# A four-layer graph network on one core: the first layer's logits and the eight-head reciprocals sent through DRAM, the head product in thirds

**Trace summary.** One profiled execution on the slowest core, in us unless ns is written; L12 is line 12 of the kernel. 1 busy time (PEld: TensorE's weight loads), 2 busy tenths in 40 slices (PEclk: granted clock), 3 DMA queues, 4 the chain that ended last, 5 costly groups with the idle time before them and its releaser, 6 DMA issues.

```text
span 2600.1 us, 64265 instructions
## 1 busy us (share of the span) xinstructions
PE 2509.9 (97%) x21569; PEld 2313.4 (89%) x21569; DVE 2204.7 (85%) x8352; ACT 2107.7 (81%) x5836; POOL 1307.7 (50%) x2279
## 2 busy tenths in 40 slices
PE   4899999999999999999999999999999999999985
PEld 3789999999999999999999999999999999999864
DVE  5588888888888888888888888888888888988874
ACT  3788888888888888888888888888888888888853
POOL 4545555555455455455455455555545545545431
PEclk9999999999999999999999999999999999999987
DMA  4000000000000000000000000000000000000000
GB/s 135 1 2 16 12 18 18 10 18 18 10 18 18 10 18 18 10 18 18 9 18 18 14 14 18 17 11 18 18 10 18 18 10 18 18 9 14 9 9 13
DMA packets 41287, 44.29 MB, mean 17 GB/s; under 512 B 2816, under 2 KB 40448, under 8 KB 40832
## 3 DMA queue, kind: packets, MB, share of 16 engines
q1 hardware_dynamic: 40816, 39.14, 4.7%
q10 hardware_dynamic: 144, 1.05, 0.1%
HBM read 23.40 MB, written 16.78 MB: 15 GB/s over the span
## 4 chain that ended last, share of the span: by engine, by line
PE 92%; ACT 2%; DVE 2%; issue 2%; POOL 1%; SPq 1%; DMA 0%; DVEq 0%; ACTq 0%; POOLq 0%
PE pA L1119 15%; PE pB L1226 14%; PE pB L1119 10%; PE pB L1193 9%; PE pE L1119 7%; PE pC L1119 7%; PE pF L1347 4%; PE pF L1119 3%; PE pF L1360 2%; PE pA L1334 2%; PE pE L1110 2%; PE pE L1425 2%; PE pC L1269 2%; PE pA L1186 2%; PE pE L1410 1%
## 5 line engine op out<-in xcount | busy, mean ns | idle before, releaser
L707 ACT ACTIVATE F_s_t<-F_s_t,F_m 128x128 f32<-128x128 f32 x1024 | 318.9, 396 | 0.0
L496 POOL TENSOR_TENSOR C_hid_low<-C_hid_t,C_hid_high 128x512 fp32r<-128x512 f32 x64 | 83.5, 1304 | 452.9 <-ACT C_hid_high L573 452.9
L1226 PE MATMUL pB<-wout_high,B_h_high 128*128 128x258 f32 x1024 | 307.5, 300 | 1.7 <-DVE B_h_low L926 1.0
L1226 PE MATMUL pB<-wout_low,B_h_high 128*128 128x258 f32 x1024 | 290.5, 284 | 0.0
L1226 PE MATMUL pB<-wout_high,B_h_low 128*128 128x258 f32 x1024 | 289.2, 282 | 0.0
L1193 PE MATMUL pB<-probs,whs 128*128 128x128 f32 x2048 | 279.6, 280 | 1.9 <-ACT wh L647 1.1
L1193 PEld LDWEIGHTS pB<-probs,whs 128*128 128x128 f32 x2048 | 251.0, 193 | 3.5 <-issue 3.0
L1119 PE MATMUL pA<-wh_high,A_hT_high 128*128 128x512 f32 x512 | 224.2, 438 | 5.1 <-POOL wh_low L398 5.1
L490 POOL TENSOR_TENSOR B_h_low<-B_e,B_h_high 128x512 fp32r<-128x512 f32 x128 | 164.3, 1284 | 89.0 <-ACT B_h_high L640 89.0
L1226 PEld LDWEIGHTS pB<-wout_high,B_h_high 128*128 128x128 f32 x1024 | 193.8, 189 | 10.3 <-DVE B_h_low L926 1.6
L1119 PE MATMUL pA<-wh_low,A_hT_high 128*128 128x512 f32 x512 | 202.8, 396 | 0.0
(11 more groups left out here) (269 smaller groups left out, 9789.2 us busy)
## 6 DMA issues: line engine op xcount, KB each, us to landing
xs<-in_x SPq DMA_DIRECT2D x64, 256.0 KB, 2.7
out_x<-xs SPq DMA_DIRECT2D x64, 256.0 KB, 2.1
probs<-in_a_heads ACTq DMA_DIRECT2D x1, 1024.0 KB, 5.4
...
```

What stands on the lines that cost most here:

```text
L707: last = act.activation(F_s_t[:, s, h, :], F_s_t[:, s, h, :], ACT.Exp, scale=-1.0, bias=F_m[:, s, h:h + 1])
L1226: last = pe.matmul(pB[:, 0, 0:D + 2], a, w[:, k, :], start=(k == 0 and i == 0), stop=(k == KH - 1 and i == 2))
```

**Starting point.**

| what | before |
|---|---|
| time, median of 3 runs | 2607.35 us (2604.97 to 2607.88) |
| span of the profiled execution | 2600.1 us |
| TensorE (PE) busy | 2509.9 us, 97% of the span |
| VectorE (DVE) busy | 2204.7 us, 85% |
| ScalarE (ACT) busy | 2107.7 us, 81% |
| GpSimd (POOL) busy | 1307.7 us, 50% |
| chain that ended last, by engine | PE 92%, ACT 2%, DVE 2%, issue 2% |
| DMA | 17 GB/s on average; loads of x 2.7 us and stores of out 2.1 us from issue to landing |

**Reference program.**

```python
def _gat_heads(x, adj, W, a):            # layer 0: W [4, 256, 256], a [4, 512]
    O = W.shape[-1]
    Wh = jnp.einsum('bnf,hfo->bhno', x, W)
    f1 = jnp.einsum('bhno,ho->bhn', Wh, a[:, :O])
    f2 = jnp.einsum('bhno,ho->bhn', Wh, a[:, O:])
    e = f1[:, :, :, None] + f2[:, :, None, :]
    e = jnp.where(e > 0, e, LEAKY_ALPHA * e)
    e = jnp.where(adj[None, None] > 0, e, NEG_INF)
    attn = jax.nn.softmax(e, axis=-1)
    return jnp.einsum('bhnm,bhmo->bhno', attn, Wh)
...
scores = jnp.einsum('bhqd,bhkd->bhqk', q, k) * scale        # layer 1, 8 heads
scores = jnp.where(mask, -jnp.inf, scores)
attn = jax.nn.softmax(scores, axis=-1)
out = jnp.einsum('bhqk,bhkd->bhqd', attn, v)
...
h = jnp.maximum(_layernorm(x, axis=-1), 0.0)
x = x + _L0_gnn_ref(h, adj, ...)
h = jnp.maximum(_layernorm(x, axis=-1), 0.0)
x = x + _L1_gnn_ref(h, adj, ...)
h = jnp.maximum(_layernorm(x, axis=-1), 0.0)
x = x + _L2_gnn_ref(h, adj, ...)
h = jnp.maximum(_layernorm(x, axis=-1), 0.0)
x = x + _L3_gnn_ref(h, adj, ...)
```

**Change tried.**

`A_f`, `A_s` and their steps on ScalarE, VectorE and GpSimd are gone. The eight columns of the logits stand in front of the 1024 columns of the heads' weights, and the product of 1032 columns is made in three parts of 344 (`A_wh_f`, `A_wh_m`, `A_wh_l`) in place of two of 512. From the copy of the first part, the SyncE queue writes f2 of a graph to a DRAM scratch, 16 bytes from each partition (`A_store`), and reads it back as one line of 2 KB to all partitions (`A_row`). GpSimd adds f1 and f2 (`A_e`), and leaky ReLU and maximum work in place in SBUF. The reciprocals of layer 1 go to DRAM in 16-byte pieces too (`F_store`), and come back spread over the partitions (`F_row`); `F_fcopy`, `F_fT`, `F_fTc`, `F_rT` and `F_rTc` are gone. The heads' output has three buffers in place of two, constants that are no longer used aren't built, and all lists of steps are new, with one for SyncE (stores of the result and loads of x stand in it too).

```diff
-B_oh.0:2 A_wh_hi.0:1 E_zT:6 C_pT:3 A_wh_lo.1:1 B_wh0.0:2 E_m.0:6 F_pTa.0:5 F_pTb.0:5 C_o:3 B_wh1.0:2 B_wh2.0:2 E_m.1:6
-B_wh3.0:2 D_zT:4 F_pTb.1:5 B_ol.1:2 E_am:6 F_pTa.1:5 D_k:4 A_s.0:1 C_hT:3 F_fT:5 F_o:5 F_rT:5 D_v:4 E_zT3:6 C_hid:3
-E_h:6 B_oh.1:2 A_wh_hi.1:1 F_out:5 B_wh0.1:2 A_s.1:1 A_pT.0:1 C_ffn:3 D_q:4 A_zT:0 E_fT:6 B_wh1.1:2 B_wh2.1:2
-B_wh3.1:2 A_pT.1:1 E_s:6 A_f:0 F_s:4 C_fT:2 B_ol.0:1 E_pT:6 C_s:2 A_wh_lo.0:0 E_o:6
+C_fT:4 E_pT:8 B_ol.0:3 C_s:4 E_o:8 A_wh_f.1:2 A_wh_m.0:2 E_zT:7 B_oh.0:3 C_pT:4 F_pTa.0:6 A_wh_m.1:2 E_m.0:7
+A_wh_l.0:2 C_o:4 B_wh0.0:3 F_pTb.0:6 B_wh1.0:3 D_zT:5 B_wh2.0:3 B_wh3.0:3 E_m.1:7 F_pTa.1:6 C_hT:4 D_k:5 E_am:7
+F_pTb.1:6 C_hid:4 D_v:5 F_o:6 E_zT3:7 B_ol.1:3 B_oh.1:3 A_wh_l.1:2 E_h:7 A_pT.0:2 C_ffn:4 F_out:6 E_fT:7 A_zT:1 D_q:5
+B_wh0.1:3 E_s:7 B_wh1.1:3 B_wh2.1:3 B_wh3.1:3 A_pT.1:2 A_wh_f.0:1 F_s:5
 """.split()
 ACT_ORDER = """
-F_pTcb.0:5 E_mjhigh.1:6 F_pTca.0:5 B_whc.0:2 D_high:4 F_pTcb.1:5 A_whc_hi.0:1 A_whc_lo.1:1 B_negl.1:2 F_pTca.1:5
...
 """.split()
 POOL_ORDER = """
-C_rstd:5 C_fcopy:4 E_rstd:7 D_rstd:5 E_right:8 E_xb:7 B_lowh.0:3 A_fleft:2 A_fright:2 D_xb:5 C_hb:4 F_fcopy:6 A_rstd:1
-E_rstd3:7 C_low:4 E_fcopy:7 B_lowh.1:3 C_xb:1
...
         wout_hl = high_low("wout", [P, KH, D + 2])
...
+        SLOTS = 3
+        whs = sb("whs", [P, SLOTS, FC + HD])
 
         B_e = sb("B_e", [P, HD])
...
+        A_line = nc.dram_tensor("A_line", [GRAPHS, P * H0], F32, kind="Internal").ap()
+        F_line = nc.dram_tensor("F_line", [PAIRS, HPC, P * G * K], F32, kind="Internal").ap()
...
+            return t[:, c, FC:FC + HD]
+
+        THIRDS = {"f": (slice(0, THIRD), 0, 0), "m": (slice(THIRD, 2 * THIRD), 1, 0), "l": (slice(2 * THIRD, 3 * THIRD), 1, 1)}
+
+        def third(part, s):
+
+            cols = THIRDS[part][0]
+            return cols, pA[:, THIRDS[part][1 + s], 0:THIRD]
...
+            def A_store(g, p, s):
+
+                done(sp, "A_whc_f", g)
+                sp.dma_start(A_line[g].rearrange("(m h) -> m h", h=H0), whs[:, g % SLOTS, H0:FC]).then_inc(S[f"A_store{s}"], 16)
+
+            def A_row(g, p, s):
+
+                sp.wait_ge(S[f"A_store{s}"], 16 * (p + 1))
+                before(sp, "A_e", g - G + 1)
+                sp.dma_start(A_row_t[:, s, :], wide(A_line[g])).then_inc(S[f"A_row{s}"], 16)
+
+            A_store, A_row = of_graph(A_store), of_graph(A_row)
+
+            def F_store(p):
+
+                done(sp, "F_recip", p)
+                sp.dma_start(F_line[p].rearrange("j (n q) -> n j q", q=G * K), F_rec[:, :, :, :].rearrange("p j g c -> p j (g c)"))\
+                    .then_inc(S["F_store"], 16)
+
+            def F_row(p):
+
+                sp.wait_ge(S["F_store"], 16 * (p + 1))
+                before(sp, "F_on", p)
+                at_first(p, sp, other_lows, WIJ)
+                sp.dma_start(F_rT_t[:, :], F_line[p].unsqueeze(1).to_broadcast([HPC, DH, P * G * K]))\
+                    .then_inc(S["F_row"], 16)
...
-            def A_fleft(p):
...
-                done(pool, "A_frest", p)
...
-            def A_fright(p):
-
-                done(pool, "A_frest", p)
...
-                f = A_f_t[:, :].bitcast(F32).rearrange("p (g m) -> p g m", g=G)
-                for h in range(H0):
-                    last = pool.tensor_scalar(A_right[:, :, h, :], f, right_keep[:, h:h + 1], right_ones[:, h:h + 1],
-                                              ALU.mult, ALU.add)
-                last.then_inc(S["A_fright"], 1)
+            def A_e(g, p, s):
+
+                pool.wait_ge(S[f"A_row{s}"], 16 * (p + 1))
+                before(pool, "A_pT", g - G + 1)
+                row = A_row_t[:, s, :].rearrange("p (m h) -> p h m", h=H0)
+                own = whs[:, g % SLOTS, 0:H0].unsqueeze(2).to_broadcast([P, H0, P])
+                pool.tensor_tensor(A_l[:, s, :, :], row, own, ALU.add).then_inc(S["A_e"], 1)
...
-            def A_fround(p):
...
-                done(act, "A_f", p)
-                before(act, "A_fright", p)
-                before(act, "A_fleft", p)
-                act.activation(A_f_t[:, :], pA[:, 0, 0:W], ACT.Copy).then_inc(S["A_fround"], 1)
...
-            def A_whc_hi(g, p, s):
-
-                done(act, "A_wh_hi", g)
-                before(act, "B_oh", g - G + 1)
-                act.activation(whs[:, s, 2:4, :].rearrange("p h d -> p (h d)"), pA[:, 1, :], ACT.Copy)\
-                    .then_inc(S["A_whc_hi"], 1)
...
+            def A_whc(part):
+
+                def step(g, p, s):
+                    cols, bank = third(part, s)
+                    done(act, "A_wh_" + part, g)
+                    if part != "l":
+                        before(act, "B_ol", g - SLOTS + 1)
+                    if part != "f":
+                        before(act, "B_oh", g - SLOTS + 1)
+                    act.activation(whs[:, g % SLOTS, cols], bank, ACT.Copy).then_inc(S["A_whc_" + part], 1)
+                return of_graph(step)
...
-                done(act, "A_s", g)
-                act.activation(pA[:, s, :], pA[:, s, :], ACT.Prelu, alpha=SLOPE_L0).then_inc(S["A_leaky"], 1)
+                done(act, "A_e", g)
+                e = A_l[:, s, :, :].rearrange("p h m -> p (h m)")
+                act.activation(e, e, ACT.Prelu, alpha=SLOPE_L0).then_inc(S["A_leaky"], 1)
...
-                done(dve, "A_fround", p)
-                rest = slice(2 * QUAD, 4 * QUAD)
-                dve.tensor_tensor(A_f_t[rest, :], pA[rest, 0, 0:W], A_f_t[rest, :].bitcast(F32), ALU.subtract)\
-                   .then_inc(S["A_frest"], 1)
...
                 for h in range(H0):
-                    last = mask_and_max(A_l[:, s, h, :], pA[:, s, h * P:(h + 1) * P], A_m[:, s, h:h + 1])
...
-            def F_fTc(p):
-
-                dve.wait_ge(S["F_rT"], RT_OPS * p + 1)
-                rows = slice(0, 3 * G * HEADS_L1)
-                dve.tensor_copy(F_fT_t[rows, :], pF[rows, 1, 0:P // 2].bitcast(BF16)).then_inc(S["F_rTc"], 1)
-
-            def F_rTc(p):
-
-                dve.wait_ge(S["F_rT"], RT_OPS * (p + 1))
-                dve.tensor_copy(F_rT_t[:, :], pF[:, 1, :]).then_inc(S["F_rTc"], 1)
+                    dve.wait_ge(S["F_store"], 16 * p)
...
             def F_on(p):
 
                 done(dve, "F_o", p)
-                dve.wait_ge(S["F_rTc"], RT_OPS * (p + 1))
-                dve.tensor_tensor(pF[:, 0, :], pF[:, 0, :], F_rT_t[:, :], ALU.mult).then_inc(S["F_on"], 1)
+                dve.wait_ge(S["F_row"], 16 * (p + 1))
+                o = pF[:, 0, :].rearrange("p (c g n) -> p c g n", c=K, g=G)
+                dve.tensor_tensor(o, o, F_rT_t[:, :].rearrange("p (n g c) -> p c g n", g=G, c=K), ALU.mult).then_inc(S["F_on"], 1)
...
-            def A_f(p):
-
-                done(pe, "A_low", p)
-                at_first(p, pe, wa_split, 4)
-                split_product(pA[:, 0, 0:W], [(*(w[:, k, :] for w in wa_hl), *(t[:, k * W:(k + 1) * W] for t in A_hT))
-                                              for k in range(K)]).then_inc(S["A_f"], 1)
-
...
-            def A_wh_hi(g, p, s):
-
-                done(pe, "A_low", p)
-                at_first(p, pe, wh_lows, 2)
-                if s == 1:
-                    done(pe, "A_whc_hi", g - 1)
-                elif p >= 4:
-                    both(pe, "F_maxa", p - 4)
-                else:
-                    before(pe, "A_attn", G * p)
-                wh = [w[:, :, 2:4, :].rearrange("p k h d -> p k (h d)") for w in wh_hl]
-                split_project(pA[:, 1, :], A_hT, s, wh).then_inc(S["A_wh_hi"], 1)
-
-            def A_wh_lo(g, p, s):
-
-                if s == 0:
-                    done(pe, "A_frest", p)
+            def A_wh(part):
+
+                def step(g, p, s):
+                    cols, bank = third(part, s)
+                    done(pe, "A_low", p)
                     at_first(p, pe, wh_lows, 2)
-                else:
-                    done(pe, "A_whc_lo", g - 1)
-                wh = [w[:, :, 0:2, :].rearrange("p k h d -> p k (h d)") for w in wh_hl]
-                split_project(pA[:, 0, :], A_hT, s, wh).then_inc(S["A_wh_lo"], 1)
-
-            def A_s(g, p, s):
-
-                done(pe, "A_fleft", p)
-                done(pe, "A_fright", p)
-                done(pe, "A_whc_lo" if s == 0 else "A_whc_hi", G * p + 1)
-                pe.matmul(pA[:, s, :], A_left[:, s * P:(s + 1) * P], A_right[:, s, :, :].rearrange("r h m -> r (h m)"),
-                          start=True, stop=True).then_inc(S["A_s"], 1)
+                    at_first(p, pe, wa_split, 2)
+                    if (part, s) == ("f", 1):
+                        done(pe, "A_whc_f", g - 1)
+                    elif (part, s) == ("m", 1):
+                        done(pe, "A_whc_f", g)
+                    elif (part, s) == ("l", 0):
+                        done(pe, "A_whc_m", g)
+                    elif (part, s) == ("l", 1):
+                        done(pe, "A_whc_l", g - 1)
+                    elif (part, s) == ("m", 0) and p >= 4:
+                        both(pe, "F_maxa", p - 4)
```

(158 more changed lines are left out.)

57 lines of the change are left out of this document (17 added, 40 removed).

**Outcome.** Slower: a run takes 7.4% more time than it did.

The changed kernel takes 2798.55 us (2797.86 to 2799.34), against 2607.14 us before: 1.0736 times as long, 95% interval 1.0721 to 1.0751. It is slower by 191 us, where 77 us less were forecast.

What follows compares the result with a forecast made beforehand. TensorE, busy 399.81 of 400 us, was taken to bound the kernel. Net 1.3 us a pair times 64 gives 83 us, less a few for pipeline ends and waits: 2530 us, range 2495 to 2590.

Steps and rivals of the forecast that it cites:

- the other engines get no worse: Off TensorE: VectorE loses work, GpSimd trades work, ScalarE has six shorter copies for four longer and loses `A_fround`.
- a copy and two small steps: In VectorE's list: the copy `F_rTc` and two small steps leave; no size in us was given.
- some 12% of slack: VectorE busy 351.63 and ScalarE 338.35 of 400 us, beside TensorE's 399.81; said to let them keep up.
- splitting and spreading for one addition: In GpSimd's list: splitting and spreading leave, one addition per graph comes; no size in us was given.
- The rival that was named: SyncE's one list, each transfer waiting for the one before, brings `F_row` late: 2 us a round on TensorE; slower, chance 0.09.
- TensorE's account: Products on TensorE's list: 1.5 us a pair leave, 0.2 at most come, net 1.3; times 64, 83 us.
- Products of 344 columns: On TensorE: 36 of them replace 24 of 512, about 0.158 us each, 5.7 us in place of 5.5.

**Why the prediction was wrong.**

**The main cause.** The change made the kernel slower (2798.55 us in place of 2607.14) because the new lists, and the new addition `A_e`, set GpSimd instructions with two tensor operands in SBUF beside VectorE's normalising steps (`D_z`, `E_z`, `A_z`) and some of its subtractions in SBUF (`B_h_low`), and those steps didn't end until the GpSimd instruction was over: a normalising step so met ended 0.15 us after it, where it takes 0.40 us alone. By the means of all, `D_z` went from 467 to 1202 ns, `E_z` from 402 to 861, `A_z` from 408 to 865, VectorE's `B_h_low` from 676 to 1059. These four groups alone rose from 285.7 to 605.1 us, 319 us, and TensorE then waited 243.6 us for VectorE. With GpSimd held back by five semaphore waits until VectorE was past these steps, one addition moved in its list for that, and the computation the same, the four groups took 289.0 us and the kernel 2541.03 us, 258 us less.

**The step that failed** is the sentence that the other engines get no worse, since VectorE loses a copy and two small steps and has some 12% of slack. It took an instruction's duration as its own property, and counted what left the list. The durations of VectorE in the profile before were those of a list in which GpSimd's two-operand additions lay for the most part beside VectorE steps that don't mind them (a reduction `F_sum` begun within one took 0.68 us, its mean). Of the two `D_z` of a round there, one met the last 0.3 us of such an instruction and took 0.44 us, the other a one-operand instruction (`A_right`) and took 0.48. All lists were new, so these neighbours were gone; and GpSimd's "splitting and spreading for one addition", counted as a trade of busy time, was for the most part a trade of a form that doesn't block for one that does. With `A_e` made of four one-operand instructions the kernel took 2705.95 us, 93 us less than with one two-operand addition, though GpSimd then worked 342 us longer on it; an `A_z` beside one of these instructions, of 1 us, took 0.50 us, and `E_z` and `D_z` 0.40.

**How far a stated rule covers it.** The Trainium skill, in "SBUF — State Buffer", section "Who interferes with whom", states that a VectorE instruction with two SBUF inputs contends with a GpSimd instruction that reads SBUF, and that one in a mode that uses both of VectorE's port pairs contends with GpSimd, whoever comes second being blocked for the whole instruction. This case agrees for GpSimd's two-operand additions: `B_h_low`, whose inputs both lie in SBUF, took 1.48 us beside one, in place of 0.68, and an `E_z` took 1.36 us, in place of 0.40. `E_z` has one tensor input, so the rule covers it only in such a mode, which no run shows. The case doesn't agree for GpSimd instructions of one tensor operand, which read SBUF too: `A_z`, begun within one of 1 us, was done in 0.50 us, before that one ended, and took 0.40 us with GpSimd idle. The same section states that a DMA doesn't contend with an engine; the case agrees as far as its bytes go: with half of them left out, the time was 2796.04 us and `D_z` 1207 ns, against 2798.55 and 1202.

**The rival that was named** was a wrong one. It had SyncE's list bring the reciprocals too late, for about 2652 us; VectorE waited 1.3 us in the whole run for that line, and the transfers' bytes cost nothing that was measured. The strongest way to the other side lay in the neighbours on GpSimd, and the profile before had the sign: GpSimd was busy for half of the time, with seven additions and subtractions of two tensor operands and 512 columns a round, 1.3 us each.

**What was right**, within a fifth, is TensorE's account: 1.5 us of products leave a round and 0.2 come, 1.3 net. Products of 344 columns were forecast 0.158 us apart and stood 0.16 apart. With GpSimd held back the round was 37.60 us, against 38.64 before: 1.04 us less, times 64 is 67 us, and 66 us were measured. So the forecast 2530 was near what the change gives once GpSimd is held back, and that gain was there under the waits: 3.8 us of waits a round on top of 37.60 make 41.4, against 41.82 in the trace of the change.

**Left open:** how much of the 191 us belongs to the lists and how much to `A_e`. The run with one-operand `A_e` bounds it roughly: 93 of 258 us went with it, but it also moved a later GpSimd subtraction (`C_low`) out of the way. Open too is whether the number of tensor operands or something else in the form of GpSimd's instruction decides, and in which mode the normalising steps run.
